# Batch 0's queries and scores started per half, and gate and up rounded behind one shared maximum

**Profiler page.** One profiled execution on the slowest core, in us unless ns is written; L12 is line 12 of the kernel. 1 busy time (PEld: TensorE's weight loads), 2 busy tenths in 40 slices (PEclk: granted clock), 3 DMA queues, 4 the chain that ended last, 5 costly groups with the idle time before them and its releaser, 6 DMA issues. The chain is left out here.

```text
span 420.1 us, 5120 instructions
## 1 busy us (share of the span) xinstructions
PE 325.0 (77%) x1908; PEld 145.3 (35%) x1908; DVE 300.7 (72%) x797; ACT 179.9 (43%) x186; POOL 56.2 (13%) x94
## 2 busy tenths in 40 slices
PE   8889888968889999892657989987820396799646
PEld 4532665535322222121235432333310182223233
DVE  5799755799896768967977750673888865707993
ACT  2316033464899989973452023311473101064000
POOL 5335801201140000010001020000000000200000
PEclk9999999999999999996777999988885588899859
DMA  4710000000000000000000000000000000000001
GB/s 162 262 50 2 0 2 0 2 0 2 2 0 2 0 0 2 0 2 0 0 2 2 0 2 0 2 0 0 2 1 0 0 0 0 2 2 0 0 2 50
DMA packets 3811, 5.81 MB, mean 14 GB/s; under 512 B 764, under 2 KB 3018, under 8 KB 3786
## 3 DMA queue, kind: packets, MB, share of 16 engines
q1 hardware_dynamic: 3786, 5.48, 3.8%
HBM read 4.94 MB, written 0.52 MB: 13 GB/s over the span
## 5 line engine op out<-in xcount | busy, mean ns | idle before, releaser
L1162 POOL TENSOR_TENSOR rstd<-veps,minus_half 128x4 f32<-128x4 f32 x22 | 22.8, 1037 | 293.3 <-DVE veps L1275 293.3
L1395 DVE RECIPROCAL rden<-ps 128x256 f32<-128x256 f32 x12 | 21.0, 1753 | 31.0 <-PE ps L502 31.0
L406 PE MATMUL ps<-ones_bf 128*128 128x512 bf16 x140 | 42.1, 454 | 1.0 <-POOL ones_bf L1145 1.0
L946 ACT ACTIVATE eT<-ps 103x2048 f32<-103x2048 f32 (+2 forms) x16 | 30.0, 1876 | 26.9 <-PE ps L486 26.9
L929 ACT ACTIVATE yT<-ps 128x512 f32<-128x512 f32 x12 | 7.0, 596 | 60.7 <-PE ps L414 60.7
L1675 DVE TENSOR_SCALAR wide<-qT,textT 128x512 f32<-128x512 f32 x77 | 31.7, 479 | 0.0
L769 PE MATMUL ps<-yT,blob 128*128 128x512 f32 x54 | 29.9, 635 | 0.0
L1389 DVE TENSOR_REDUCE smax<-ps 128x16 f32<-128x1232 f32 (+1 forms) x24 | 28.1, 1224 | 1.3 <-PE ps L452 1.2
L414 PE MATMUL ps<-blob,y 128*128 128x128 f32 x80 | 13.7, 304 | 15.8 <-DVE y L1292 9.0
L1292 DVE TENSOR_SCALAR y<-x_sb,mv,rstd 128x128 f32<-128x128 f32 x64 | 19.2, 363 | 8.0 <-POOL rstd L1162 7.9
L787 PE MATMUL ps<-eT,wpad 128*32 128x512 f32 x152 | 20.6, 602 | 3.7 <-ACT eT L1060 3.7
(11 more groups left out here) (292 smaller groups left out, 641.4 us busy)
## 6 DMA issues: line engine op xcount, KB each, us to landing
blob<-blob_dram SPq DMA_DIRECT2D x2, 896.0 KB, 8.1
blob<-blob_dram SPq DMA_DIRECT2D x1, 647.0 KB, 5.4
blob<-blob_dram SPq DMA_DIRECT2D x1, 640.0 KB, 4.3
blob<-blob_dram SPq DMA_DIRECT2D x1, 580.0 KB, 5.1
x_sb<-x_dram SPq DMA_DIRECT2D x2, 256.0 KB, 3.0
out_dram<-x_sb SPq DMA_DIRECT2D x2, 256.0 KB, 2.3
blob<-blob_dram SPq DMA_DIRECT2D x1, 492.0 KB, 5.0
maskT_words<-mask_dram SPq DMA_DIRECT2D x1, 77.0 KB
```

Of the source, the lines that this page charges most:

```text
L406: nc.tensor.matmul(ps[:, bank, :], ones_bf[:], bc(ones_bf[:].unsqueeze(1), [P, 4, P]), start=True, stop=True)
L946: nc.scalar.activation(eT[0:c1 - c0, p, :, :], ps[0:c1 - c0, 0:4, :], ACT.Exp).then_inc(s.exp_ready, 1)
L1162: nc.gpsimd.tensor_tensor(rstd[:, h], veps[:, h], minus_half[:, h], ALU.pow).then_inc(s.rstd_ready, 1)
L1395: own.do(V.reciprocal(rden[:, n], sums_at(b)[:, n]))
```

**Starting point.**

| what | before |
|---|---|
| median of three timed runs | 423.55 us (422.61 to 424.59) |
| profiled execution, its time | 421.89 us |
| its span | 420.1 us |
| busy over the span: TensorE, VectorE, ScalarE, GpSimd | 77%, 72%, 43%, 13% |
| 216.91 to 231.55 us (end of a feed-forward, norm): VectorE busy, granted clock | 11.26 us of 14.64, 0.77 |
| 231.55 to 245.83 us (queries, scores of the second attention) | 11.36 us of 14.28, 1.00 |
| 292.00 to 309.00 us (gate, up) | 12.86 us of 17.00, 0.90 |
| 309.00 to 323.43 us (sigmoid, product, its step) | 11.58 us of 14.43, 0.58 |
| 323.43 to 335.90 us (times up, its step) | 11.09 us of 12.47, 0.50 |
| 335.90 to 353.25 us (down projection, norm, queries) | 9.12 us of 17.35, 0.82 |
| 353.25 to 363.70 us (scores of the third attention) | 10.28 us of 10.45, 0.95 |

**Reference program.**

```python
# attentions L2 and L3: 16 heads of 8 channels, 77 keys (L2 also adds biases and a mask)
q = x1 @ wq.T
dots = einsum('bhnd,bhmd->bhnm', q, k) * 8 ** -0.5
out = einsum('bhnm,bhmd->bhnd', softmax(dots), v) @ wo.T + bo

def act_qdq(x):                  # one step for the whole tensor
    scale = maximum(max(abs(x)) / 32767.0, 1e-12)
    return clip(round(x / scale), -32768.0, 32767.0) * scale

# feed-forward L2, intermediate width 384
x = act_qdq(x)
up = act_qdq(x @ lpbq_dequant(w_up).T)
gate = act_qdq(x @ lpbq_dequant(w_gate).T)
sig = fixed_qdq_u16(sigmoid(gate))
gate = act_qdq(gate * sig)
o = act_qdq(gate * up)
return o @ lpbq_dequant(w_down).T
```

**Patch.** In both attentions the two halves are transposed, projected and scaled one at a time, batch 0's first tile of scores standing in front of half 1's transposes; ScalarE scales the queries in place of VectorE. Tile 0 and tile 1 of the scores use the same four banks. In the feed-forward up is projected ahead of the gate, each half as soon as it is there; one spread serves both maxima; ScalarE takes part of the rounding from VectorE; the last rounding of half 0 is handed over by two tiles. Fills in front of the second attention go from 10 to 4, in front of the down projection from 6 to 3. The norm in front of the second attention goes half by half, that in front of the third adds half 1's rows before half 0 is scaled.

```diff
-BUSY = {... "block 4": 10, ... "block 5 output": 6, "block 6": 16, ...}
+BUSY = {... "block 4": 4, ... "block 5 output": 3, "block 6": 16, ...}
 # TensorE
+        def scores_bank(a, t):
+            return 4 * (t % 2) if a == 0 or t > 0 else 4
...
+                        if a > 0:
+                            pe.wait_ge(s.v_read, 6)
+                    elif t == 1 and a > 0:
+                        pe.wait_ge(s.scores_read, NT * a + 1)
+                    elif t == 2 and a > 0:
+                        pe.wait_ge(s.qT_ready, 2 * a + 2)
...
                 for t in range(NT):
                     scores(t)
+                    if t == 0 and second_half is not None:
+                        second_half()
+            def queries_of(L, half, turned_bank, wname, bank):
+                transposes(L, (turned_bank, turned_bank), (half,))
+                if half == 1:
+                    fill(2, 1)
+                pe.wait_ge(s.yT_ready, 2 * L + half + 1)
+                nc.tensor.matmul(ps[:, bank, :], W(wname), yT[1][:, half * HALF:(half + 1) * HALF], ...)
-            turned_and_projected(6, (0, 2), yT[1], "wq1", (4, 5))
-            attention(1, True, "wo1", "bo1", None)
+            queries_of(6, 0, 0, "wq1", 2)
+            attention(1, True, "wo1", "bo1", None, second_half=lambda: queries_of(6, 1, 0, "wq1", 2))
-            pe.wait_ge(s.yT_ready, 16)
-            for k in range(2):
+            for k in (1, 0):
...
+                        if n < 2:
+                            pe.wait_ge(s.yT_ready, 15 + n)
-                if k == 0:
-                    spread_max(1)
+            spread_max(1, 2)
             spread_max(2)
             spread_max(3)
-            spread_max(4)
...
-                    if t == 4 * half:
-                        pe.wait_ge(s.oq_ready, half + 1)
+                    if t in (0, 2):
+                        pe.wait_ge(s.oq_ready, t // 2 + 1)
+                    elif t == 4:
+                        pe.wait_ge(s.oq_half, 1)
...
-            turned_and_projected(8, (2, 3), yT[1], "wq2", (4, 5))
-            attention(2, False, "wo2", "bo2", None)
+            queries_of(8, 0, 2, "wq2", 3)
+            attention(2, False, "wo2", "bo2", None, second_half=lambda: queries_of(8, 1, 2, "wq2", 3))
 # ScalarE
+            def queries_scaled(a, L, turned_bank, bank, bias):
+                for half in range(2):
+                    copy_T(L, yT[1], (turned_bank, turned_bank), halves=(half,))
+                    act.wait_ge(s.proj_psum, 2 * a + 2 + half + 1)
+                    nc.scalar.activation(qT[:, half * HALF:(half + 1) * HALF], ps[:, bank, :], ACT.Identity, bias=bias,
+                                         scale=8.0 ** -0.5).then_inc(s.qT_ready, 1)
...
+                        if n == 11:
+                            act.wait_ge(s.part_max, 2)
+                        if n == 11:    # after the eleventh copy: the sigmoid's table
+                            nc.scalar.activation(first_sig[:], minus_half[:, 0:1], ACT.Sigmoid)
+            act.wait_ge(s.steps_ready, 2)
+            act.wait_ge(s.gu2_ready, 12)
+            nc.scalar.activation(wide[:, halves[1]], ..., bias=plus_magic[:], scale=gate_scale).then_inc(s.gq_half, 1)
             for i in range(2):
                 act.wait_ge(s.gq_ready, i + 1)
+                nc.scalar.activation(sig[:, halves[i]], wide[:, halves[i]], ACT.Sigmoid, ...)
+            round_up(0)          # plus MAGIC, minus MAGIC, all on ScalarE
+            round_up(1)
+            act.wait_ge(s.steps_ready, 3)
             nc.scalar.activation(wide[:, halves[1]], ..., bias=plus_magic[:], scale=prod_scale).then_inc(s.pq_half, 1)
+            act.wait_ge(s.steps_ready, 4)
+            nc.scalar.activation(wide[:, halves[1]], ..., bias=plus_magic[:], scale=out_scale).then_inc(s.out_half, 1)
+            act.wait_ge(s.out_half, 1)
+            nc.scalar.activation(wide[:, halves[1]], ..., bias=minus_magic[:], scale=1.0).then_inc(s.oq_half, 1)
 # VectorE
-            normalise(x_tiles, add)
-            scale_q(1, (4, 5), col("bq1"), 8.0 ** -0.5)
+            normalise(x_tiles, add, in_turn=True)
...
-            find_largest([projected_max(n) for n in range(6)])
-            row_largest()
-            steps_of(gate_at, x_at)
+            find_largest([projected_max(n) for n in range(12)], 2)
+            row_largest(2)
+            steps_of(up_at, x_at, 2)
-            for h in halves:
-                own.do(scaled(wide, h, gate_at))
+            for i, h in enumerate(halves):
+                if i == 0:
+                    own.do(scaled(wide, h, gate_at))
+                else:
+                    dve.wait_ge(s.gq_half, 1)
                 V.tensor_scalar(wide[:, h], wide[:, h], -MAGIC, None, ALU.add).then_inc(s.gq_ready, 1)
-            find_largest([projected_max(n) for n in range(6, 12)])
-            row_largest()
-            round_sigmoid(0)
-            steps_of(up_at, x_at)
-            scaled(wide2, halves[0], up_at).then_inc(s.uq_ready, 1)
-            round_sigmoid(1)
-            for h in halves:
-                own.settle()
+            for i, h in enumerate(halves):
+                dve.wait_ge(s.sig_ready, i + 1)
+                own.do(V.tensor_scalar(sig[:, h], sig[:, h], 65535.0 / 65536.0, SIG_MAGIC, ALU.min, ALU.add))
                 own.go(V.scalar_tensor_tensor(wide[:, h], sig[:, h], -SIG_MAGIC, wide[:, h], ALU.add, ALU.mult))
...
-            for h in halves:
-                own.do(scaled(wide, h, out_at))
-                V.tensor_scalar(wide[:, h], wide[:, h], -MAGIC, None, ALU.add).then_inc(s.oq_ready, 1)
+            prod = wide[:, halves[0]].rearrange("p (c n) -> p c n", c=I2C)
+            for n in (slice(0, 2 * P), slice(2 * P, 4 * P)):
+                own.do(V.tensor_scalar(prod[:, :, n], prod[:, :, n], gsc[:, out_at + 1:out_at + 2], MAGIC, ALU.mult, ALU.add))
+                V.tensor_scalar(prod[:, :, n], prod[:, :, n], -MAGIC, None, ALU.add).then_inc(s.oq_ready, 1)
...
-            normalise(x_tiles, add, in_turn=True)
-            scale_q(2, (4, 5), 0.0, 8.0 ** -0.5)
+            normalise(x_tiles, add, in_turn=True, arrive_first=True)
```

More of the change, by code:

```diff
@@ L53 @@
 EPS = 1e-5
-BUSY = {"start": 18, "block 2": 8, "block 3": 10, "block 4": 10, "block 5": 10,
-        "block 5 rounding": 4, "block 5 output": 6, "block 6": 16, "block 7": 10, "block 7 half": 20}
+BUSY = {"start": 18, "block 2": 8, "block 3": 10, "block 4": 4, "block 5": 10,
+        "block 5 rounding": 4, "block 5 output": 3, "block 6": 16, "block 7": 10, "block 7 half": 20}
 MAGIC = 1.5 * 2.0 ** 23
@@ L130 @@
     "mask_ready": "GpSimd: the attention mask",
-    "qT_ready": "DVE: a batch's queries, scaled",
+    "query_bias": "GpSimd: the second attention's query bias, scaled",
+    "qT_ready": "a batch's queries, scaled (DVE in the first attention, ScalarE in the others)",
     "scores_ready": "TensorE: a tile's scores, by token",
@@ L175 @@
     "gu2_psum": "TensorE: a bank of gate or up", "gu2_ready": "ScalarE: it is out of PSUM",
+    "steps_ready": "DVE: a tensor's step and its inverse",
+    "gq_half": "ScalarE: half 1 of the gate is rounded, with MAGIC",
     "gq_ready": "DVE: half of the gate is rounded", "sig_ready": "ScalarE: its sigmoid",
-    "uq_ready": "DVE: half of up is rounded, with MAGIC", "uq_half": "ScalarE: the other half",
-    "up_ready": "ScalarE: without MAGIC",
+    "uq_ready": "ScalarE: half of up is rounded, with MAGIC", "up_ready": "ScalarE: without MAGIC",
     "pq_ready": "DVE: half of sigmoid times gate is rounded", "pq_half": "ScalarE: the other half",
-    "oq_ready": "DVE: half of the product is rounded", "ff16_rows": "TensorE: a half of the output rows",
+    "oq_ready": "DVE: two tiles of the product's half 0 are rounded",
+    "out_half": "ScalarE: half 1 is rounded, with MAGIC", "oq_half": "ScalarE: without it", "ff16_rows": "TensorE: a half of the output rows",
     "e2m3_rows": "TensorE: a half of the output rows",
@@ L230, in build @@
         qT = sb("qT", [P, TOK])
+        bq1_scaled = sb("bq1_scaled", [P, 1])
         smax = [sb(f"smax{i}", [P, TB, 4, 4]) for i in range(2)]
@@ L295, in build @@
         brec = sb("brec", [P, 36])
-        gmx = sb("gmx", [P, 8])
+        gmx = sb("gmx", [P, 18])
         grow = sb("grow", [1, 8])
@@ L302, in build @@
         first_exp = sb("first_exp", [P, 1])
+        first_sig = sb("first_sig", [P, 1])
         w3q = sb("w3q", [P, P])
@@ L420, in row_bias, with attention @@
                 return nc.tensor.matmul(out, ones_bf[:], bias_hi[:, a:a + w], start=start, stop=stop)
-            def attention(a, masked, wname, bname, resid, early=None, tail=None, middle=None):
+            def attention(a, masked, wname, bname, resid, early=None, tail=None, middle=None, second_half=None):
                 pieces = PIECES[a]
@@ L568, in turned_and_projected @@
                                      stop=True).then_inc(s.proj_psum, 1)
+            def queries_of(L, half, turned_bank, wname, bank):
```

(96 more changed lines are left out.)

8 lines of the change are left out of this document (3 added, 5 removed).

**Predicted.** The prediction took the chain to run mostly over VectorE, so the start of its long groups counts. Gains of 1.4 + 3.5 + 0.8 = 5.7 us gave 417.8 us, range 414.8 to 420.6.

**Effect.** Run time went down by 1.5%.

| what | before | after |
|---|---|---|
| median | 423.08 us (421.32 to 424.59, 4 runs) | 416.75 us (415.40 to 417.98, 4 runs) |
| ratio | | 0.9849, 95% interval 0.9803 to 0.9895 |
| profiled execution, its time | 421.89 us | 417.12 us |
| its span | 420.1 us | 415.1 us |
| busy: TensorE, VectorE, ScalarE, GpSimd | 77%, 72%, 43%, 13% | 77%, 71%, 46%, 14% |

The kernel became faster by 1.5%. Between the two profiles the gain is 5.0 us of span. The table cuts both traces at the same marks and gives the length of each stretch, worked out from starts and durations in the timelines. A mark is the start of a VectorE group, unless it says more.

What follows compares the result with a forecast made beforehand.

Steps and rivals of the forecast that it cites:

- the down projection and the third entry: After the feed-forward's product: earlier down-projection start, less fills and half 1's second trip, with tile 0 early: 0.8 us net.
- The sum of 5.7 us: Whole kernel: 1.4 us at the second entry, 3.5 us in the feed-forward, 0.8 us from the down projection, giving 417.8 us.
- The entry: Second attention's entry: tile 0's maxima at about 232, tile 1 waits until about 235.6; one tile's 1.40 us won, nothing else.
- The feed-forward: Between the attentions: the product's magnitude was to start at about 314.2 instead of 317.70, so 3.5 us won.
- the earlier start of the projections: Feed-forward: projections start after the first half's copy, 0.7 us earlier, with the second six maxima falling under them.
- That wait: Feed-forward: the wait for the sigmoid with nothing beneath it, named as coming back against the gain, no size given.
- The earlier start of the projection: Down projection: it starts some 0.9 us earlier after its step, by the split in two tiles.
- the fills and the second trip through TensorE and ScalarE: Before the third attention's eight maxima: 16 fills and half 1's second trip give back some of the down projection's gain.
- The way to end slower: Masked scores: fewer fills drop the clock to 1.2 GHz; five tiles cost 7 us, ending near 425 us; chance of slower 0.04.

**Why the prediction was right, and where a size was off.**

The main cause of the measured gain is that VectorE's long groups start sooner in two places, as the prediction had it. In the feed-forward one shared maximum for up and gate, and rounding done by ScalarE beside VectorE, bring the product's magnitude (the maximum of sigmoid times gate) forward by 2.9 us: it starts 26.47 us after y's rounding in place of 29.38. At the attentions' entries one tile's maxima run while half 1's queries are made: 1.43 us at the second attention. From the product's magnitude on, the down projection and the third entry add 1.6 us by the end of that attention's maxima. With the entries alone changed, the second entry (from the rounding of half 1's hidden layer to the last maxima) took 25.77 us in place of 27.22 and the feed-forward stretch stayed at 29.37; with the feed-forward alone changed, that stretch took 26.17 us.

The sum of 5.7 us lay near the measured 6.3 us between the medians and 5.0 us between the two traces. In part that is luck: one term was 0.6 us too large and another 0.8 us too small, a loss of 1.3 us behind them was not counted, and some of each is the clock of the run.

- The entry was forecast to win one tile's maxima, 1.4 us, and nothing else. It won 1.43 us, with tile 0's maxima at 231.74 us (forecast: about 232) and tile 1's at 235.26 (forecast: about 235.6). With half 1's queries put back ahead of all scores, though still made by halves, the entry took 29.28 us, of which about 1.3 us go with a lower clock: halves alone bring nothing. What the forecast did not count is the clock. In the run without the early scores it was 0.74 from 233 to 239 us, where it was 1.00 with them. The entry took 25.77 to 25.79 us in the five traces that have the early tile, and 27.22, 28.15 and 29.28 us in the three without it.
- The feed-forward was forecast to win 3.5 us and won 2.91. Of the 0.6 us that is missing, 0.4 us is the earlier start of the projections, counted at 0.7 us. They did start 0.71 us earlier, but the clock was 0.73 until ScalarE's first copy, in place of 1.00, so that the first maximum came only 0.31 us earlier. In the changed kernel traced again it came 0.21 us earlier, in three other traces of this feed-forward 0.61 to 0.74 us. From the first maximum to the product's magnitude 2.60 us was won, of 2.8 us forecast. In this part the work handed to ScalarE, about 2 us of VectorE's, was worth 1.12 us net: with both roundings put back on VectorE, the gate's, 0.97 us, ran in the 0.78 us in which VectorE otherwise waits for the sigmoid, so that only 0.19 us of it came back, and 0.93 us of up's. That wait the forecast had named as something that comes back.
- For the down projection and the third entry 0.8 us was forecast, and 1.6 us was won by the end of the maxima. The earlier start of the projection, counted at 0.9 us, was 0.53 us: adding MAGIC and taking it away took 0.75 and 0.69 us for half the columns, in place of 1.02 and 0.96. From the projection's start to the end of half 1's scaling 0.17 us more was won. Two things meet there: with the entries alone changed, which has the norm's new order, that way took 12.76 us, and with the feed-forward alone, which has the new hand-over to the projection, 14.14 us, beside 13.48 before. The term that was too small is the third entry: the fills and the second trip through TensorE and ScalarE were to take back some of the gain there, but this stretch won 0.97 us, and 0.95 us of it was lost again with half 1's queries put back ahead of all scores.
- The sum of 5.7 us counted no loss behind the third attention's maxima. There were two in the trace, 0.29 us ahead of the first exponentials and 0.99 us behind y's last product. The second is the 20 fills in front of the last transposes: they took 6.33 us in place of 5.35 and ended after y in both kernels. Whether it belongs to the change or to the clock of the run stays open: the gap between y and the transposes was 1.76 us before and 2.75 and 2.81 us in two traces of the changed kernel, but 1.58 us with the two roundings put back and 1.19 us without the early tile. With 12 fills it was 0.06 us.
- The way to end slower, a lower clock through the masked scores because of fewer fills, did not come: the granted clock was 1.00 from 227 to 262 us in the trace after. It came at the third attention, as this line of the stretches after shows (length, busy us of TensorE, weight loads, VectorE, ScalarE, GpSimd, granted clock):

```profile
352.00:359.00 7.00, 6.72 (x40) 1.98 (x32) 6.58 (x5) 0.00 (x0) 1.44 (x6) 0.50 0.01 2
```

That is half speed, 1.2 GHz. With 12 fills at the end, a change far behind this place, about the same stretch ran at full clock,

```profile
352.40:358.80 6.40, 3.98 (x41) 1.54 (x38) 5.94 (x5) 0.00 (x0) 1.60 (x7) 1.00 0.01 3
```

and the way from half 1's scaling to the first exponentials took 15.75 us in place of 17.30. So the clock of that run cost the changed kernel about 1.5 us there. Traced again, the changed kernel paid it once more (17.24 us); with the two roundings put back it did not (15.74 us). Why the clock falls there in some traces and not in others, no run shows.

What stays open is the size of the gain in the plain times, and the share of each part in it. Between medians, the entries alone won 5.1 us (419.91 beside 425.04) and the feed-forward alone 3.7 us (421.39 beside 425.04), together 8.8; the whole won 6.3 us (416.75 beside 423.08) and, timed again, 7.4 us (417.83 beside 425.27), or about 3.5 us by the ratio of 0.9918 of that second timing. In single traces the parts win 2.6 and 1.7 us and the whole 4.8. The 17 runs of the kernel before lie between 417.65 and 428.46 us. That some of them lose the clock at the second entry is likely, since one trace with that entry shows it, but it was not shown run by run.

**What to carry to other kernels.**

Where one engine's long groups set the pace, look for a group that can run inside a wait it already has; here a tile's maxima, 1.40 us, fitted into the time in which the other half's queries were made. Work handed to another engine is worth its duration less the wait that it would have filled anyway (here 1.12 us of some 2), so read the idle time of the new order and not of the old one. When a run of fills stands in front of work, check when it ends: it ends at its own time, not when the data is there. And before a miss of half a microsecond is put down to the change, look at the granted clock of that stretch in more than one trace.

**What the runs showed that was not expected.**

- TensorE's granted clock differs between runs at the same place of the same program text. The old entry of the second attention ran at 1.00 from 227 to 247 us in one trace and at 0.76 from 235 to 240 us in another, and its two projections took 1.98 and 3.38 us. The Trainium skill, page "TensorE: Matmul & The Clock Gate", Part 1 (the HAM clock gate), calls the number of slow matmuls ahead of the clock's rise at a kernel's start "run-variable". These traces show a clock that varies between runs in the middle of a kernel too.
- One masked tile of scores, 1.5 us of matmuls, went with a full clock between the halves: with it the transposes of half 1 took 0.62 us and 1.12 us without it, with the same 4 fills ahead of half 0 in both. Without it there is one trace only.
- The sigmoid's table load took 1.28 us in both kernels. It stood between up's last copy and the sigmoid before, and lies under the last two maxima now. The Trainium skill, page "ScalarE: Activation LUTs", section "What ACT_TABLE_LOAD costs", gives about 1,283 ns for the load, which agrees; the drain of about 1,380 ns that it adds is not seen here, since the load starts within 0.02 us of the copy in front of it and the next activation starts 0.01 us after it (0.02 us in the kernel before).
